# Layer norm's factor and epsilon folded into ScalarE's Square and the sum of squares, with a Newton chain of eight instructions

## The chip, the core and the metric

The kernel runs on one core of one Trainium2 chip. What counts is the time of one launch in device microseconds, as a median over several runs. TensorE (PE) multiplies matrices out of SBUF into PSUM, ScalarE (ACT) applies functions, VectorE (DVE) does elementwise work, reductions and turns, GpSimd (POOL) does elementwise work and issues DMAs, and SyncE (SP) issues DMAs.

## The reference, cut to what matters

128 images of 64 x 64 x 3 go through a tower: a linear lift to 32 channels with a layer norm, four layers of a spectral convolution plus a 1 x 1 convolution, each closed by a layer norm (and a GELU in the first three), a head of three small matmuls, and then an attention and a small mixture of experts over the result. The change touches the five layer norms of the tower alone:

```python
def layer_norm(x, g, b):
    mu = jnp.mean(x, axis=-1, keepdims=True)
    var = jnp.mean((x - mu) ** 2, axis=-1, keepdims=True)
    return (x - mu) * jax.lax.rsqrt(var + EPS) * g + b     # 32 channels, EPS = 1e-5

h = layer_norm(x @ fc0_w + fc0_b, ln0_g, ln0_b)
for i in range(LAYERS):
    x1 = spectral_conv(h, w1, w2)                          # rfft2, 12 x 12 modes twice, irfft2
    x2 = jnp.einsum('bchw,oc->bohw', h, conv_w[i]) + conv_b[i][None, :, None, None]
    h = layer_norm(x1 + x2, ln_g[i], ln_b[i])              # moved to the last axis
    if i < LAYERS - 1:
        h = gelu(h)
```

## The kernel before

The images are worked on in 32 quads of four. One pass over the quads is a stage: the stem (lift, first norm), three passes for the first three layers, and a last one that runs the fourth layer and the head together. `quads` writes the order of all passes, and every engine runs its own `body` over the same sequence of quads, so that the order of the work on each engine is fixed in the code. Semaphores carry the rest.

A quad has four steps k, and each step two units (wh = 0 and 1) of 128 partitions x 512 columns: 16 pixels of 32 channels. The mean over the channels has been taken out of the weights beforehand, so that a unit in PSUM is already centred. Its norm then runs like this:

- ScalarE squares the unit from PSUM into `y_sq[wh]` (`square`, L1174) and copies it into `y_sb` (`keep_y`, L1178). `square` waits until the sum two units back has read its buffer.
- VectorE sums the squares over the 32 channels (`sums`, L1358, 16 sums a partition and unit, into `ss`).
- After two steps (four units, 64 sums a partition) VectorE runs `rsqrt_half`, nine small instructions L1364 to L1380 on 128 x 64 that depend on one another: factor and epsilon (L1364, into `var`), a first guess from the bits of the float (L1366), and two refinements. There are 320 such chains, two in a quad and pass.
- VectorE multiplies the unit by the result (`normed`, L1351); this waits for `NEWTON` steps a chain on the semaphore `norm_step`. TensorE turns the unit (`turn_out`, L936), ScalarE applies gain, bias and GELU (`gelu`, L1190), TensorE turns it back (L945) and ScalarE copies it for the forward transform (`px`, L1183).

Around this, TensorE runs the forward transform (L961, L974), the inverse one (L901, L916), the mixing of modes (L1000) and the 1 x 1 convolution (L924); VectorE turns blocks between the two parts of a transform (`turn_w` L1339, `turn_z` L1333, `turn_modes` L1345). TensorE's L974 and L1000 and VectorE's turns share PSUM banks and wait for one another. In the quads 8 to 23 of a stage ScalarE also multiplies weights by signs (L1208, a strided write, and L1214, a plain one), and GpSimd adds them. In the first and last eight quads GpSimd loads and stores modes and TensorE mixes them. In the stem `take_x` on ScalarE (L1167) copies an input in groups of 12 columns into a buffer with other steps.

All tiles named here lie in one buffer of SBUF and are handed out by `carve` one behind the other; `y_sq` has two of 512 columns, `var` 64. GpSimd sets constants at the start and releases ScalarE, VectorE and TensorE with `const_zero` (L771 to L773).

Of the kernel before, what the change touches and what calls it, by code (L numbers as in the profile page):

```python
# [6 lines left out]
B, HH, WW, CH, LAYERS, M = 128, 64, 64, 32, 4, 12  # L7
# [2 lines left out]
MODES = KX * M  # L10
COMP = 4
EPS = 1e-5
F1, F2 = 128, 64
OCH = 4
ROUNDS = 2 * (CH // OCH)
PARTS = ((0, 4), (4, 3), (7, 3), (10, 3))
LOW_K = 7
RUN = KX * CH
NEWTON = 9
D, E, H = 64, 8, 128  # L20
PAIRS = 8
STEPS = B // 2 // PAIRS
# [4 lines left out]
def vit_tower(nc, x, p, cst, out, scratch):  # L27
    f32, i32, f32r = mybir.dt.float32, mybir.dt.int32, mybir.dt.float32r
    ALU, ACT, AX = mybir.AluOpType, mybir.ActivationFunctionType, mybir.AxisListType
# [3 lines left out]
    with ctx:  # L33
# [3 lines left out]
        def sem(name):  # L37
            return ctx.enter_context(nc.semaphore(name))
# [8 lines left out]
        def carve(n):  # L47
            at = taken[0]
            taken[0] += n
            assert taken[0] <= B * MODES  # L50
            return big[:, at:at + n]
# [1 line left out]
        h_in = [carve(2048) for _ in range(2)]  # L53
        h_new = [carve(2048) for _ in range(2)]
        y_sb = [carve(512) for _ in range(8)]
        y_sq = [carve(512) for _ in range(2)]
        h_px = [carve(512) for _ in range(4)]
        ss, rstd = (carve(128).rearrange("p (j n) -> p j n", j=2) for _ in range(2))
        var, nt = carve(64), carve(64)
        t_w = carve(2048).rearrange("p (j n) -> p j n", j=2)  # L60
        z_first = carve(1024)
        mix_sum = carve(24)
# [73 lines left out]
        def wait(eng, name, value):  # L136

            if isinstance(value, int) and value <= 0:
                return
            which = s[name] if isinstance(name, str) else name  # L140
            eng.wait_ge(which, value + sum(start for other, start in primed if other is which))
# [92 lines left out]
        def keep(n, rows=128):  # L234
# [33 lines left out]
        a = {n: sem("a_" + n) for n in (  # L268
            "const", "in", "h", "nrm", "nrmt", "nrmtc", "q", "k", "v", "qc", "kc", "vc", "s", "d2", "dist", "dm", "p", "pn", "pt",
            "ptc", "at", "atc", "o", "feat", "featt", "feattc", "logit", "ex", "exc", "w", "wt", "wtc", "up", "bc", "g", "gw",  # L270
            "down", "yc", "yt", "out", "stored", "step", "ones", "qb2",
            "split", "fcopy", "wlow")}
# [246 lines left out]
        def attention_vector(dve, newton):  # L519
# [11 lines left out]
            def experts(i, t0, t1):  # L531
                for t in range(t0, t1):
                    dve.wait_ge(a["g"], i * 2 * E + t + 1)
                    dve.wait_ge(a["bc"], i * 2 * E + t + 1)
                    wait(dve, a["down"], i * 2 * E + t - 1)
                    v_.tensor_tensor(hidw[t % 2], hid[t % 2], ps[2][:, :], ALU.mult).then_inc(a["gw"], 1)
# [13 lines left out]
            def attention(it, both):  # L550
# [8 lines left out]
                def norm(dst, src, t):  # L559
# [8 lines left out]
                    if both and t is not None:  # L568
                        experts(it - 1, t + 1, t + 2)
                    v_.tensor_scalar(a_var, a_var, 1.0 / D, EPS, ALU.mult, ALU.add).then_inc(a["step"], 1)  # L570
                    newton(dve, a["step"], it * DVE_STEPS + c[0] + 1, a_rs, a_nt, a_var)
# [195 lines left out]
        def _(pool):  # L767
            for which, start in primed:
                pool.sem_inc(which, start)
            for t in (fc3_w[:, :], fc0_bd, conv_bd[:, :, :], y_kt[:, :, :]):  # L770
                nc.gpsimd.memset(t, 0.0)  # L771
            nc.gpsimd.memset(one_row[:, :], 1.0)
            nc.gpsimd.memset(x_cur, 1.0).then_inc(s["const_zero"], 1)  # L773
            pool.wait_ge(s["const_in"], consts[0])
# [383 lines left out]
        def _(act):  # L1158
            af = nc.scalar.activation
# [11 lines left out]
            def square(unit, wh, of):  # L1171
                act.wait_ge(s["y_done"], unit + 1)
                wait(act, "ss_done", unit - 1)
                af(y_sq[wh], of[:, wh, :], ACT.Square).then_inc(s["sq_done"], 1)  # L1174

            def keep_y(unit, k, wh, of):
                wait(act, "t1_done", unit - 7)
# [38 lines left out]
            def body(n, q, front, back1, back2, nxt, ph, part=None, chunk=None, seq=None, mixed=0, slots=None):  # L1216
# [10 lines left out]
                for k in range(4):  # L1227
# [8 lines left out]
                    if back1 == "head":  # L1236
                        pair = 4 * (n - 1 - LAST) + k
                        v, opening = 2 * pair, isinstance(pair, int) and pair == 0
                        if opening:
                            for j in range(2):  # L1240
                                act.wait_ge(h_stored[j], 16 * LAST)
                            act.wait_ge(s["t2_done"], 8 * LAST)
                        g1(v, 0)
                        if not opening:
                            g2(v - 1, pair - 1, 1, 1)
                        g1(v, 1)
                        if front is not None:
                            square(unit, 0, ps_y)
                            keep_y(unit, k, 0, ps_y)
                        g2(v, pair, 0, 0)  # L1250
                        g1(v + 1, 0)
                        g2(v, pair, 0, 1)
                        g1(v + 1, 1)
                        g2(v + 1, pair, 1, 0)
                        if front is not None:
                            square(unit + 1, 1, ps_y)
                            keep_y(unit + 1, k, 1, ps_y)
                        continue
                    if front in MIXED and back1 in STORED:
                        of = y_of(k % 2, True)  # L1260
                        px(turned - 2, k, 0, 2 * (n - 1) + k // 2)
                        if kind in STORED:
                            gelu(turned, m, kt, 0, kind)
                        if slots is not None and k == 3:
                            sign_w2(ph, q - 8, slots[1], 1)
                        square(unit, 0, of)
                        px(turned - 1, k, 1, 2 * (n - 1) + k // 2)
                        if kind in STORED:
                            gelu(turned + 1, m, kt, 1, kind)
                        keep_y(unit, k, 0, of)  # L1270
                        square(unit + 1, 1, of)
                        keep_y(unit + 1, k, 1, of)
                        if slots is not None and k == 1:
                            sign_w1(ph, q - 8, o, slots[0])
                            sign_w2(ph, q - 8, slots[0], 0)
                        if slots is not None and k == 2:
                            sign_w1(ph, q - 8, o, slots[1])
                        continue
# [23 lines left out]
        def _(dve):  # L1302
            v_ = nc.vector
# [9 lines left out]
            for g in range(4):  # L1313
                r = slice(32 * g, 32 * g + 32)
# [6 lines left out]
            def groups(t):  # L1321
                return t.rearrange("p (a c) -> p a c", c=32)
# [24 lines left out]
            def normed(unit, half, k, wh):  # L1347
                dve.wait_ge(s["y_read"], unit + 1)
                dve.wait_ge(s["norm_step"], NEWTON * (half + 1))
                at = 16 * (2 * (k % 2) + wh)  # L1350
# [4 lines left out]
            def sums(unit, k, wh):  # L1355
                dve.wait_ge(s["sq_done"], unit + 1)
                at = 16 * (2 * (k % 2) + wh)
                v_.tensor_reduce(ss[:, k // 2, at:at + 16], groups(y_sq[wh]), AX.X, ALU.add).then_inc(s["ss_done"], 1)  # L1358

            def rsqrt_half(n, j):  # L1360

                step, at, r, t, v = s["norm_step"], NEWTON * (2 * n + j), rstd[:, j, :], nt[:, :], var[:, :]
                dve.wait_ge(s["ss_done"], 8 * n + 4 * j + 4)
                v_.tensor_scalar(v, ss[:, j, :], 64.0 / 9.0 / CH, 64.0 / 9.0 * EPS, ALU.mult, ALU.add).then_inc(step, 1)  # L1364
                dve.wait_ge(step, at + 1)
                v_.tensor_scalar(r.bitcast(i32), v.bitcast(i32), -0.5, float(0x5F3759DF), ALU.mult, ALU.add).then_inc(step, 1)  # L1366
                dve.wait_ge(step, at + 2)
                v_.tensor_tensor(t, r, r, ALU.mult).then_inc(step, 1)
                dve.wait_ge(step, at + 3)
                v_.tensor_tensor(t, t, v, ALU.mult).then_inc(step, 1)  # L1370
                dve.wait_ge(step, at + 4)
                v_.scalar_tensor_tensor(t, t, -10.0 / 3.0, t, ALU.add, ALU.mult).then_inc(step, 1)
                dve.wait_ge(step, at + 5)
                v_.scalar_tensor_tensor(r, t, 5.0, r, ALU.add, ALU.mult).then_inc(step, 1)
                dve.wait_ge(step, at + 6)
                v_.tensor_tensor(t, r, r, ALU.mult).then_inc(step, 1)
                dve.wait_ge(step, at + 7)
                v_.scalar_tensor_tensor(t, t, -4.5 / 64.0, v, ALU.mult, ALU.mult).then_inc(step, 1)
                dve.wait_ge(step, at + 8)
                v_.scalar_tensor_tensor(r, t, 1.5, r, ALU.add, ALU.mult).then_inc(step, 1)  # L1380

            def mix(part, seq, k, count, of):
# [31 lines left out]
            def body(n, q, front, back1, back2, nxt, ph, part=None, chunk=None, seq=None, mixed=0, slots=None):  # L1414
                for k in range(4):
# [39 lines left out]
                    if front is not None:  # L1455
                        sums(unit, k, 0)
                        if k == 1 and both:
                            turn_modes(n - 2)
                        sums(unit + 1, k, 1)
# [125 lines left out]
```

## Time and profile before

| | |
|---|---|
| median of 3 runs | 5455.23 us (5449.39 to 5459.4) |
| the profiled execution | 5451.53 us, of which the span is 5449.8 us |
| busy: TensorE | 4984.3 us (91%) |
| busy: VectorE | 3838.4 us (70%), 7702 instructions |
| busy: ScalarE | 3866.9 us (71%) |
| busy: GpSimd | 891.3 us (16%) |
| the chain that ended last, by engine | PE 59%, DVE 13%, ACT 12%, issue 11%, DMA 2% |

Busy shares are means over stages that differ. The chain is followed back from the last instruction: at each step to what released it, or to the instruction ahead of it on its engine. "Issue" is time in which an engine waited for nothing that the profile shows. Durations of neighbours on one engine overlap, so what one instruction costs its engine is the time from its start to the next start.

### The profile page before, as it was taken

How to read it: one execution, taken by the hardware profiler on the slowest of the kernel's cores; microseconds unless marked ns; L12 is line 12 of the kernel's file. 1: busy time of each engine (PE TensorE's matmuls, PEld its weight loads, DVE VectorE, ACT ScalarE, POOL GpSimd, SP SyncE). 2: the span in 40 equal slices, each digit the busy share in tenths (PEclk: the TensorE clock that was granted, in tenths of full speed). 3: DMA queues.
4: the chain of work that ended last, by engine and by line, in shares of the span. 5: the costliest groups of instructions: out<-in, count | busy, mean ns of one | idle time of the engine just before them, and what ended most of it. 6: DMA issues, size and time to landing. Idle time of an engine off the chain costs nothing.

```text
span 5449.8 us, 134904 instructions
## 1 busy us (share of the span) xinstructions
PE 4984.3 (91%) x43556; PEld 2874.9 (53%) x43556; DVE 3838.4 (70%) x7702; ACT 3866.9 (71%) x6261; POOL 891.3 (16%) x1359
## 2 busy tenths in 40 slices
PE   5888899999999999999999999999999999768777
PEld 2444567666767666776667734433333333334433
DVE  4888899888989888998888955555455554354454
ACT  5999877888767888777887766677777777523333
POOL 0134221333212332222332200000000000000000
PEclk9999999999999999999999999999999999878888
DMA  1344567677777676776677722311111111000000
GB/s 63 136 144 165 158 204 242 230 236 231 241 236 238 225 241 226 250 247 229 224 241 238 243 82 69 70 47 55 48 51 54 47 54 47 11 4 4 8 8 4
DMA packets 222595, 756.33 MB, mean 139 GB/s; under 512 B 74033, under 2 KB 113202, under 8 KB 156730
## 3 DMA queue, kind: packets, MB, share of 16 engines
q1 hardware_dynamic: 175162, 632.45, 33.9%
q0 software_dynamic: 47104, 119.60, 8.9%
q8 instruction: 194, 3.18, 0.2%
q14 instruction: 135, 1.11, 0.1%
HBM read 397.49 MB, written 354.42 MB: 138 GB/s over the span
## 4 chain that ended last, share of the span: by engine, by line
PE 59%; DVE 13%; ACT 12%; issue 11%; DMA 2%; SPq 1%; ACTq 1%; DVEq 1%; POOL 0%; POOLq 0%
PE ps_y L924 9%; PE ps_t L1030 8%; PE ps_t L936 5%; PE ps_y L916 5%; PE ps_f L924 4%; PE ps_f L1015 4%; PE ps_t L945 4%; ACT big L1174 3%; PE ps_t L1039 2%; PE ps_s L961 2%; ACT big L1183 2%; PE ps_y L1000 2%; DVE big L1358 2%; DVE big L1339 2%; ACT big L1178 2%
## 5 line engine op out<-in xcount | busy, mean ns | idle before, releaser
L1358 DVE TENSOR_REDUCE big<-big 128x16 f32<-128x512 f32 x1280 | 857.0, 680 | 677.2 <-ACT big L1174 674.4
L1351 DVE TENSOR_TENSOR big<-big 128x512 f32<-128x512 f32 x1280 | 886.7, 699 | 32.9 <-DVE big L1380 18.6
L1174 ACT ACTIVATE big<-ps_y 128x512 f32<-128x512 f32 x892 | 550.2, 617 | 470.1 <-PE ps_y L924 417.6
L1190 ACT ACTIVATE big<-ps_t,g_now 128x512 f32<-128x512 f32 x1024 | 823.5, 804 | 7.9 <-PE ps_t L936 7.9
L936 PE MATMUL ps_t<-ident,big 128*128 128x128 f32 x5120 | 793.1, 278 | 30.3 <-DVE big L1351 22.4
L924 PEld LDWEIGHTS ps_y<-conv_now,big 128*128 128x128 f32 x5088 | 617.2, 191 | 362.8 <-issue 362.8
L1183 ACT ACTIVATE big<-ps_t 128x512 f32<-128x512 f32 x1024 | 635.3, 620 | 158.5 <-PE ps_s L961 111.4
L924 PE MATMUL ps_y<-conv_now,big 128*128 128x128 f32 x5088 | 717.9, 284 | 0.0
L936 PEld LDWEIGHTS ps_t<-ident,big 128*128 128x128 f32 x5120 | 572.2, 141 | 275.5 <-issue 233.8
L945 PE MATMUL ps_t<-ident,big 128*128 128x128 f32 x4096 | 634.8, 278 | 70.3 <-ACT big L1183 65.0
L945 PEld LDWEIGHTS ps_t<-ident,big 128*128 128x128 f32 x4096 | 466.0, 142 | 227.5 <-issue 117.1
L1030 PE MATMUL ps_t<-big,fc_w 128*64 128x512 f32 x2048 | 553.0, 618 | 4.2 <-issue 3.3
L1178 ACT ACTIVATE big<-ps_y 128x512 f32<-128x512 f32 x892 | 556.2, 623 | 0.0
L924 PEld LDWEIGHTS ps_f<-conv_now,big 128*128 128x128 f32 x3104 | 375.9, 191 | 141.4 <-issue 141.4
L924 PE MATMUL ps_f<-conv_now,big 128*128 128x128 f32 x3104 | 439.6, 285 | 0.0
L1202 ACT ACTIVATE big<-ps_t,fc_b 128x512 f32<-128x512 f32 x512 | 354.6, 693 | 117.8 <-PE ps_t L1030 117.8
L1174 ACT ACTIVATE big<-ps_f 128x512 f32<-128x512 f32 x388 | 238.3, 614 | 248.0 <-PE ps_f L924 247.9
L1400 DVE COPY w_raw<-ps_t 128x512 f32<-128x512 f32 x256 | 176.9, 691 | 231.5 <-PE ps_t L936 231.5
L1197 ACT ACTIVATE big<-ps_f,fc_b 128x1024 f32<-128x1024 f32 x256 | 286.8, 1120 | 61.5 <-PE ps_s L1021 61.2
L828 POOL COPY x_out<-fw_sb 128x312 f32<-128x312 f32 x256 | 106.7, 447 | 1262.9 <-DVE fw_sb L1345 1227.1
L796 POOL TENSOR_TENSOR wslot<-wslot,w_raw 128x576 f32<-128x576 f32 x128 | 236.3, 1846 | 431.8 <-DVE big L1351 405.6
L819 POOL DMA_DIRECT2D ymodes<-y_st x256 | 154.1, 624 | 862.9 <-DVE y_st L1394 860.0
(197 smaller groups left out, 7619.5 us busy)
## 6 DMA issues: line engine op xcount, KB each, us to landing
hstore<-big SPq DMA_DIRECT2D x256, 1024.0 KB, 4.2
big<-hstore SPq DMA_DIRECT2D x256, 1024.0 KB, 5.3
xmodes<-x_out SPq DMA_DIRECT2D x128, 312.0 KB, 4.4
y_kt<-ymodes SPq DMA_DIRECT2D x512, 78.0 KB
ymodes<-y_st POOLq DMA_DIRECT2D x192, 144.0 KB, 5.7
ymodes<-y_st POOLq DMA_DIRECT2D x64, 192.0 KB, 5.4
mix_room<-xmodes POOLq DMA_DIRECT2D x32, 336.0 KB, 7.3
mix_room<-xmodes POOLq DMA_DIRECT2D x64, 168.0 KB, 9.0
```

Source lines behind the costliest of these rows:

```text
L924: last = mm(y_of(k % 2, both)[:, wh, 128 * b:128 * b + 128], h_in[k // 2][:, at:at + 128], conv_now[:, :], start=False, stop=(b == 3))
L936: last = nc.tensor.transpose(ps_t1[:, 128 * b:128 * b + 128], y_sb[2 * k + wh][:, 128 * b:128 * b + 128], ident[:, :])
L945: last = nc.tensor.transpose(ps_t2[:, 128 * b:128 * b + 128], h_new[k // 2][:, at:at + 128], ident[:, :])
L1030: last = mm(ps_t2[64 * i:64 * i + 64, :], fc2_w[:, :], gelu1[2 * pr + i], start=True, stop=True)
L1174: af(y_sq[wh], of[:, wh, :], ACT.Square).then_inc(s["sq_done"], 1)
L1178: af(y_sb[2 * k + wh], of[:, wh, :], ACT.Copy).then_inc(s["y_read"], 1)
L1183: af(h_px[2 * (k % 2) + wh], ps_t2[:, :], ACT.Copy).then_inc(s["px_done"], 1)
L1190: af(h_new[k // 2][:, at:at + 512], ps_t1[:, :], ACT.Identity if kind == "stem" else ACT.Gelu, bias=g_now[:, 1:2], scale=g_now[:, 0:1]).th ...
L1197: af(h_new[0][:, 1024 * half:1024 * half + 1024], src, ACT.Gelu, bias=fc1_b[:, :]).then_inc(s["g1_done"], 1)
L1202: af(gelu2[2 * wh + pr], ps_t2[:, :], ACT.Gelu, bias=fc2_b[:, :]).then_inc(s["g2_done"], 1)
L1351: v_.tensor_tensor(groups(y_sb[2 * k + wh]), groups(y_sb[2 * k + wh]), rstd[:, k // 2, at:at + 16].unsqueeze(2).to_broadcast([128, 16, 32] ...
L1358: v_.tensor_reduce(ss[:, k // 2, at:at + 16], groups(y_sq[wh]), AX.X, ALU.add).then_inc(s["ss_done"], 1)
```

## The change

The sum of squares no longer gets its factor and its epsilon in an instruction of its own. ScalarE's Square gets a scale, so that each square comes out multiplied by 64 / 9 / 32. Each group of 32 squares gets a 33rd column that holds 64 / 9 x 1e-5, set once by GpSimd at the start; Square writes around it, and the sum runs over 33 columns. The Newton chain then reads `ss` itself, has eight instructions, and `var` is gone.

```diff
+SQ_SCALE = (64.0 / 9.0 / CH) ** 0.5
+SQ_EPS = 64.0 / 9.0 * EPS
-NEWTON = 9
+NEWTON = 8
-        y_sq = [carve(512) for _ in range(2)]
+        y_sq = [carve(528).rearrange("p (a c) -> p a c", c=33) for _ in range(2)]
-        var, nt = carve(64), carve(64)
+        nt = carve(64)
+            for t in y_sq:
+                nc.gpsimd.memset(t[:, :, CH:CH + 1], SQ_EPS)
 def square(unit, wh, of):
-                af(y_sq[wh], of[:, wh, :], ACT.Square).then_inc(s["sq_done"], 1)
+                af(y_sq[wh][:, :, 0:CH], of[:, wh, :].rearrange("p (a c) -> p a c", c=CH), ACT.Square, scale=SQ_SCALE
+                   ).then_inc(s["sq_done"], 1)
 def sums(unit, k, wh):
-                v_.tensor_reduce(ss[:, k // 2, at:at + 16], groups(y_sq[wh]), AX.X, ALU.add).then_inc(s["ss_done"], 1)
+                v_.tensor_reduce(ss[:, k // 2, at:at + 16], y_sq[wh], AX.X, ALU.add).then_inc(s["ss_done"], 1)
 def rsqrt_half(n, j):
-                step, at, r, t, v = s["norm_step"], NEWTON * (2 * n + j), rstd[:, j, :], nt[:, :], var[:, :]
+                step, at, r, t, v = s["norm_step"], NEWTON * (2 * n + j), rstd[:, j, :], nt[:, :], ss[:, j, :]
                 dve.wait_ge(s["ss_done"], 8 * n + 4 * j + 4)
-                v_.tensor_scalar(v, ss[:, j, :], 64.0 / 9.0 / CH, 64.0 / 9.0 * EPS, ALU.mult, ALU.add).then_inc(step, 1)
-                dve.wait_ge(step, at + 1)
                 v_.tensor_scalar(r.bitcast(i32), v.bitcast(i32), -0.5, float(0x5F3759DF), ALU.mult, ALU.add).then_inc(step, 1)
...
```

The other seven instructions of the chain are the same, each with its wait one step lower.

## Rows read from the trace of the kernel before

**Rows 1.** Busy time by stage: stretch, its length, then each engine.

```profile
60.00:660.00 600.00, 489.61 (x4637) 274.04 (x4639) 505.04 (x1066) 546.71 (x993) 166.64 (x246) 0.99 0.42 143
660.00:3150.00 2490.00, 2395.17 (x25793) 1706.57 (x25787) 2183.15 (x4297) 1966.40 (x3446) 696.29 (x1061) 1.00 0.72 234
3150.00:4690.00 1540.00, 1520.12 (x9752) 602.37 (x9750) 792.14 (x1534) 1087.12 (x1494) 26.02 (x43) 1.00 0.18 54
```

The engines stand in the order PE, PEld, DVE, ACT, POOL, and then TensorE's granted clock, the DMA share and GB/s.

**Rows 2.** The chain, its first and last L1364, and one slow one: start, us, what.

```profile
61.49 0.20 DVE big L1364
...
907.49 0.36 DVE big L1364
...
907.87 0.21 DVE big L1366
...
2952.78 0.39 DVE big L1364
```

**Rows 3.** The chain through one quad in the middle of a layer.

```profile
1123.47 0.70 DVE big L1358
1124.19 0.21 DVE big L1364
1124.42 0.21 DVE big L1366
1124.65 0.24 DVE big L1368
...
1129.79 0.34 DVE big L1358
...
1132.47 0.95 PE ps_s L974 x16
...
1138.65 0.04 ACT big L1174
...
1146.74 0.68 ACT big L1174
```

**Rows 4.** VectorE by line and shape: count, busy us, mean ns, idle us before, releaser.

```profile
L1358 DVE TENSOR_REDUCE big<-big 128x16 f32<-128x512 f32 x1280 | 857.0, 680 | 677.2 <-ACT big L1174 674.4
L1364 DVE TENSOR_SCALAR big<-big 128x64 f32<-128x64 f32 x320 | 71.9, 225 | 9.0
L622 DVE TENSOR_REDUCE big<-big 128x64 f32<-128x512 f32 x8 | 5.5, 686 | 0.3
L623 DVE TENSOR_REDUCE big<-big 128x8 f32<-128x64 f32 x8 | 1.8, 220 | 0.3
L1305 DVE MEMSET ps_s<- 128x1024 f32 x1 | 0.9, 912 | 27.6 <-DMA fc_w<-in_tok_fc_w 27.6
```

**Rows 5.** ScalarE by line and shape, the copy of the input.

```profile
L1167 ACT ACTIVATE big<-big 128x192 f32<-128x192 f32 x64 | 21.1, 407 | 0.0
```

**Rows 6.** ScalarE in order of time: start, duration, what; x2 is a pair.

```profile
29.73 0.62 ACT L1167 ACTIVATE big<-big 128x192 f32<-128x192 f32 x2
...
420.79 0.66 ACT L1167 ACTIVATE big<-big 128x192 f32<-128x192 f32 x2
421.29 0.63 ACT L1183 ACTIVATE big<-ps_t 128x512 f32<-128x512 f32 x1
...
425.48 1.41 ACT L1208 ACTIVATE wslot<-w_raw,c_sign 128x576 f32 x1
426.57 0.85 ACT L1214 ACTIVATE w_raw<-w_raw,c_sign 128x576 f32<-128x576 f32 x1
427.20 0.70 ACT L1183 ACTIVATE big<-ps_t 128x512 f32<-128x512 f32 x1
```

**Rows 7.** TensorE's waits, stem and layers: us in total, times, longest.

```profile
PE ps_t L936 <- DVE big L1351: 19.2, 46, 1.3
PE ps_f L1000 <- DVE big L1339: 11.7, 7, 2.0
PE ps_s L974 <- DVE z_second L1333: 20.4, 48, 0.6
```

More of the change, by code:

```diff
@@ L1363, in rsqrt_half @@
                 dve.wait_ge(s["ss_done"], 8 * n + 4 * j + 4)
-                v_.tensor_scalar(v, ss[:, j, :], 64.0 / 9.0 / CH, 64.0 / 9.0 * EPS, ALU.mult, ALU.add).then_inc(step, 1)
+                v_.tensor_scalar(r.bitcast(i32), v.bitcast(i32), -0.5, float(0x5F3759DF), ALU.mult, ALU.add).then_inc(step, 1)
                 dve.wait_ge(step, at + 1)
-                v_.tensor_scalar(r.bitcast(i32), v.bitcast(i32), -0.5, float(0x5F3759DF), ALU.mult, ALU.add).then_inc(step, 1)
+                v_.tensor_tensor(t, r, r, ALU.mult).then_inc(step, 1)
@@ L1367, in rsqrt_half @@
                 dve.wait_ge(step, at + 2)
-                v_.tensor_tensor(t, r, r, ALU.mult).then_inc(step, 1)
[L1369 to L1374, printed above, removed]
+                v_.tensor_tensor(t, t, v, ALU.mult).then_inc(step, 1)
@@ L1375, in rsqrt_half @@
+                dve.wait_ge(step, at + 3)
+                v_.scalar_tensor_tensor(t, t, -10.0 / 3.0, t, ALU.add, ALU.mult).then_inc(step, 1)
+                dve.wait_ge(step, at + 4)
+                v_.scalar_tensor_tensor(r, t, 5.0, r, ALU.add, ALU.mult).then_inc(step, 1)
+                dve.wait_ge(step, at + 5)
+                v_.tensor_tensor(t, r, r, ALU.mult).then_inc(step, 1)
                 dve.wait_ge(step, at + 6)
-                v_.tensor_tensor(t, r, r, ALU.mult).then_inc(step, 1)
+                v_.scalar_tensor_tensor(t, t, -4.5 / 64.0, v, ALU.mult, ALU.mult).then_inc(step, 1)
@@ L1377, in rsqrt_half @@
                 dve.wait_ge(step, at + 7)
-                v_.scalar_tensor_tensor(t, t, -4.5 / 64.0, v, ALU.mult, ALU.mult).then_inc(step, 1)
-                dve.wait_ge(step, at + 8)
                 v_.scalar_tensor_tensor(r, t, 1.5, r, ALU.add, ALU.mult).then_inc(step, 1)
```

## The prediction, made before the kernel was run

> **What bounds the kernel now.** I read four views: the busy time by stage, the chain of work that ended last (listed piece by piece through the whole span), the waits of TensorE, and the groups of VectorE instructions by line and shape. The first is for finding which engine is full in which stage, the second for finding where the edited instructions set the end, and the last two for prices and slack.
>
> The stages differ [rows 1]. In the stem (60 to 660 us) ScalarE is busy 547 of 600 us and VectorE 505. In the three layers in the middle (660 to 3150 us) TensorE is busy 2395 of 2490 us and VectorE 2183. In the head (3150 to 4690 us) TensorE is busy 1520 of 1540 us and VectorE only 792. The attention tail does not run the edited code.
>
> The edited instructions are on the chain only in places. Its listing holds L1364, the instruction that is removed, 80 times out of 320: the first at 61.49 us, the last at 2952.78 us [rows 2]. None is in the head, where VectorE idles half of the time, so the head gives nothing back. I followed each of the 80 to the place where the chain leaves VectorE. In 47 it is the forward transform L974 on TensorE; these lie in the middle quads of a layer, one in each 24 us, where ScalarE also signs weights. In 13 it is the mode mixing L1000 (end of the stem), in 8 the transpose L936 (start of the stem), in 6 the transform L961, in 6 something else. In such a middle quad the reader sees a reduce at 1123.47, L1364 right behind it, the Newton chain, turns and two more reduces on VectorE without a hole, and TensorE taking over at 1132.47 [rows 3].
>
> **The instruction that goes.** Between the start of L1364 and that of L1366 lie 1124.42 - 1124.19 = 0.23 us [rows 3], and that is what one chain loses, since L1366 then starts where L1364 did: both wait for the reduce. Over all 320 L1364 costs 71.9 us of busy time [rows 4], most of it where nothing waits for it. Where the first step is slow (0.36 us at 907.49, with L1366 at 0.21 behind it, [rows 2]), I take the stall to pass to L1366, which becomes the first step and is also a tensor_scalar, so that 0.23 us is saved there too. The other end is that the stall goes with L1364: 0.36 plus 0.02 of issue, 0.15 us more at 6 such places, 0.9 us in all. The tile var goes; every later tile in the buffer moves by 32 columns, which I cost at nothing.
>
> **The reduce that grows.** Each of the 1280 sums reads 33 columns a group, 528 instead of 512. A reduce of 512 takes 686 ns and one of 64 takes 220 ns [rows 4]: 466 / 448 = 1.04 ns a column, so 16 columns cost 0.017 us. Over 1280 that is 21 us of VectorE, less than the 72 us removed. On the chain it counts three times in a middle quad (the first of the three at 1123.47, the last at 1129.79, [rows 3]) and about once in the other places.
>
> **The Square.** Its scale becomes another constant and its output is written in 16 groups of 32 columns with one column skipped behind each. The trace of before has no Square that writes so. The nearest row is L1167, which writes 192 columns in 16 broken groups of 12: two of them took 0.62 us alone, and with 407 ns for one the second began 0.21 us behind the first; that is a third of the 0.63 us which the unbroken L1214 of 576 columns takes from its start to the next start [rows 5, 6]. So the breaks cost nothing there. In the stem the pair lasts 0.50 us until L1183 starts [rows 6], 0.25 us each, 0.04 us above 0.21 for the same 16 groups; this is the upper bound, 40 ns a Square, if none of it is a wait of L1183. A gain I exclude, since the same elements are written. I take 0, by the pair that nothing follows, and keep 0 to 40 ns.
>
> The Trainium skill speaks against this edit (SBUF — State Buffer, the note on cachelines under "Door 1: The DMA port swizzle"): SBUF is accessed in lines of 16 bytes, and an access that crosses into a new line pays. L1208, which strides by a whole row for each element, agrees with it: 1.09 us for 576 columns against 0.63 us for L1214 [rows 6]. By the rule about 7 us of the sum below would be left (13 ns a Square, the lower end of the second rival), by the pair of L1167 all of it.
>
> **The memsets.** Two more small ones run on GpSimd before const_zero is released. VectorE's first wait there, 27.6 us, ends with a DMA [rows 4], so they are covered by the loads; without that cover they would cost less than 1 us, once.
>
> **The sum.** Middle quads: 47 x (0.23 - 3 x 0.017) = 8.4 us. TensorE had idled 20.4 us in 48 such handovers, 0.42 us each [rows 7], over twice the 0.18 us, so its own order is not what comes next. L1000: 13 x (0.23 - 0.017) = 2.8 us; the idle time there is 11.7 us in 7 [rows 7]. L936: 8 x 0.21 = 1.7 us, of which I take half, because ScalarE is nearly full in the stem and becomes the next to be late (the waits at L936 are 19.2 us in 46, [rows 7]). The 12 other places: 2.6 us, half as well, since the slack there is not shown. About 36 reduces on the chain outside these places cost 0.6 us. Together 8.4 + 2.8 + 0.85 + 1.3 - 0.6 = 12.7 us. The profiled execution took 5451.5 us for a span of 5449.8 us, 3.7 us under the median of the runs shown, 5455.2 us. From 5451.5 the sum gives 5438.8 us; I predict for the median, 5455.2 - 12.7 = 5442.5 us.
>
> **The rivals.**
> 1. Another path comes last. ScalarE in the stem, or the DMA waits at the layers' borders, take back half and more of the gain, and 3 to 9 us are left: 5446 to 5452 us. For it: with 95 us of idle time in 2490, TensorE is close to its own limit in the layers [rows 1]. Against it: the slack of 0.42 us at 48 handovers.
> 2. The broken write costs. On the chain lie four Squares in each middle quad (the first at 1138.65, the last at 1146.74, [rows 3]), 188 in all, and at most the 256 of the stem, where ScalarE sets the pace: 444. At L1208's price of (1.09 - 0.63) / 576 = 0.0008 us for each column written elsewhere, one more for each of 16 groups is 13 ns a Square, 5.7 us, and the time is 5448 us; at the upper bound of 40 ns it is 17.8 us, and the time 5460 us. The gain is gone at 12.7 / 444 = 29 ns.
> 3. Slower: Square pays L1208's price for every column. That is 512 x 0.0008 = 0.41 us a Square. In the stem 256 x 0.41 = 105 us meet 53 us of idle time on ScalarE; in the 47 middle quads four on the chain are 1.6 us each, 77 us. The time would be 5455 + 52 + 77 - 13 = about 5571 us. It decides from 53 ns a Square on, where 444 Squares eat the gain and 0.2% besides. Against it: the groups here are 32 columns of unbroken writes, not single ones.
> 4. The change does not do what it says: a reduce over groups of 33 runs worse than its column count, say 0.08 us instead of 0.017. Three on the chain of a middle quad then eat 0.24 us and the gain is gone: about 5455 us. Against it: the groups of 33 lie back to back, so the reads have no gap.
>
> **How the numbers follow.** 0.2% is 10.9 us, about what a measurement of this kernel can tell from no change. Forecast (10 to 16 us less) 0.53, rival 1 0.25, rival 2 0.12, rival 3 0.04, rival 4 0.06. Faster by over 0.2%: 0.50, most of the forecast's share. Within 0.2%: 0.43, from the forecast's lower edge and rivals 1, 2 and 4. Slower: 0.07, rival 3 and the ends of 2 and 4. The range goes from 5434 us, where all 14.9 us of handover gains count and the median falls as low as before's lower runs, to 5456 us, which takes in rivals 1 and 4 and the lower part of rival 2.
>
> **What would show it.** In the profile after: 320 instructions fewer on VectorE and L1366's counterpart right behind the reduce; the reduce at some 697 ns; the Square at the same mean as before to within 10 ns, and as far ahead of the copy behind it as now; each middle quad 0.18 us shorter; the head unchanged to within 1 us. A Square that is over 29 ns dearer, or a middle quad that keeps its length although the chain got shorter, makes the prediction wrong.

## The result, and the profile after

The median after is 5430.79 us (six runs, 5427.2 to 5436.58), beside 5450.68 us (six runs, 5445.99 to 5459.4) of the kernel before on the same chip: 19.9 us less. The ratio is 0.9961, with a 95% interval of 0.9949 to 0.9974. So the sign was forecast, but the time lies below the range's lower end of 5434 us. The forecast had started from a base of 5455.2 us, the median of the three runs shown then; with three more it is 4.5 us lower. The profiled execution took 5430.78 us, of which the span is 5429.1 us, 20.7 us less than before.

In the kernel after, the lines of the prediction have moved a little: the Square is L1178, the sum L1363, the chain's first step L1369, the product L1356, and TensorE's L936, L974 and L1000 are L940, L978 and L1004.

The page of after, busy time by engine and the shares of the chain that ended last:

```profile
PE 4977.4 (92%) x43556; PEld 2869.5 (53%) x43556; DVE 3785.1 (70%) x7382; ACT 3867.6 (71%) x6261; POOL 891.4 (16%) x1361
...
PE 68%; ACT 11%; issue 9%; DVE 8%; DMA 1%; SPq 1%; ACTq 1%; DVEq 0%; POOL 0%; POOLq 0%
```

VectorE has 320 instructions and 53 us fewer. Its share of the chain fell from 13% to 8%, TensorE's rose from 59% to 68%: in after, TensorE's own order of work sets the end in more places.

The stages of after, with the columns of [rows 1]:

```profile
60.00:660.00 600.00, 492.92 (x4686) 275.19 (x4686) 502.93 (x1024) 551.61 (x1002) 169.90 (x251) 1.00 0.42 145
660.00:3150.00 2490.00, 2404.76 (x25880) 1707.97 (x25880) 2147.88 (x4094) 1971.03 (x3450) 693.76 (x1058) 1.00 0.72 234
3150.00:4690.00 1540.00, 1517.91 (x9710) 599.61 (x9706) 782.08 (x1469) 1092.44 (x1499) 25.20 (x41) 1.00 0.18 54
```

The sixth number shows what I had passed over: TensorE's granted clock in the stem is now 1.00, where [rows 1] had 0.99.

The edited operations, after by line and shape (count, busy us, mean ns, idle before, releaser):

```profile
L1363 DVE TENSOR_REDUCE big<-big 128x16 f32<-128x528 f32 x1280 | 881.6, 698 | 709.6 <-ACT big L1178 707.2
...
L1369 DVE TENSOR_SCALAR big<-big 128x64 int32<-128x64 int32 x320 | 68.2, 213 | 8.9
...
L1178 ACT ACTIVATE big<-ps_y 128x512 f32<-128x512 f32 x892 | 550.8, 617 | 469.0 <-PE ps_y L928 417.5 <-PE ps_y L894 45.3 <-DVE big L1363 1.4
```

The same view of before, the Square:

```profile
L1174 ACT ACTIVATE big<-ps_y 128x512 f32<-128x512 f32 x892 | 550.2, 617 | 470.1 <-PE ps_y L924 417.6 <-PE ps_y L890 47.4
```

The sum went from 680 to 698 ns, the Square stayed at 617. The new first step has a mean of 213 ns and 8.9 us of idle time ahead of it, nearly the 9.0 us that L1364 had [rows 4].

ScalarE of after in order of time (start, us, what), a Square and the copy behind it:

```profile
417.04 0.62 ACT L1178 ACTIVATE big<-ps_y 128x512 f32<-128x512 f32 x1
417.52 0.63 ACT L1183 ACTIVATE big<-ps_y 128x512 f32<-128x512 f32 x1
```

The copy starts 0.48 us behind the Square, as before (422.43 and 422.91 us there).

VectorE of after in order of time, in a middle quad:

```profile
1111.82 0.70 DVE L1363 TENSOR_REDUCE big<-big 128x16 f32<-128x528 f32 x1 [1.43 <-ACT big L1178]
1112.56 0.20 DVE L1369 TENSOR_SCALAR big<-big 128x64 int32<-128x64 int32 x1
1112.79 0.22 DVE L1371 TENSOR_TENSOR big<-big 128x64 f32<-128x64 f32 x1
```

The guess from the bits stands right behind the sum, and 0.23 us later comes the next step. So the prices of the step, the sum and the Square came out. What did not is how much shows in the time.

**Where the time went.** I laid the starts of the 320 chains of after beside those of before. After leads by 3.0 us at quad 23 (late in the stem), by 10.6 us at quad 32 (the stem's end), by 20.8 us at the end of the third layer, and by hardly more through the head (21.0). In quads 23 to 32 the lead grows by 0.21 us a chain on the path, as forecast, but between them in three single steps of 1.5 to 1.8 us. Those lie where before's granted clock falls and after's doesn't. In before such a fall looks like this, TensorE in order of time, idle time and releaser in brackets:

```profile
652.04 0.60 PE L936 MATMUL ps_t<-ident,big 128*128 128x128 f32 x4
654.67 0.90 PE L1000 MATMUL ps_f<-wslot,mix_room 128*32 128x128 f32 x24 [2.03 <-DVE big L1339]
655.50 0.94 PE L945 MATMUL ps_t<-ident,big 128*128 128x128 f32 x4
656.23 1.06 PE L936 MATMUL ps_t<-ident,big 128*128 128x128 f32 x4
657.22 2.06 PE L890 MATMUL ps_y<-big 49*128 49x512 f32 x4
```

And the same stretch of before in windows of 1 us: stretch, length, TensorE's busy time, granted clock, DMA share, GB/s:

```profile
654.00:655.00 1.00, 0.33 (x12) 1.00 0.31 131
655.00:656.00 1.00, 1.00 (x27) 0.87 0.95 393
656.00:657.00 1.00, 1.00 (x7) 0.50 1.11 451
657.00:658.00 1.00, 1.00 (x4) 0.50 0.92 283
658.00:659.00 1.00, 1.00 (x4) 0.50 0.97 298
659.00:660.00 1.00, 1.00 (x29) 0.93 0.66 139
660.00:661.00 1.00, 1.00 (x20) 1.00 0.67 150
```

TensorE waits 2.03 us for VectorE's turn and then works without a break, and its clock is at 0.50 (1.2 instead of 2.4 GHz) from late in the first busy microsecond on. Four matmuls of L890 last 2.06 us instead of 1.13. Summed over the rows, 0.13 + 3 x 0.50 + 0.07 = 1.70 us of full clock are lost.

Before 760 us the profiled execution of before has six such falls (at 212, 632, 656, 680, 704 and 727 us), that of after two (628 and 696 us). By windows of 24 us, one a quad, with the same columns, before:

```profile
624.00:648.00 24.00, 20.61 (x241) 0.93 0.52 181
648.00:672.00 24.00, 20.56 (x234) 0.93 0.67 181
672.00:696.00 24.00, 20.61 (x255) 0.93 0.43 147
696.00:720.00 24.00, 20.56 (x237) 0.93 0.66 166
720.00:744.00 24.00, 20.60 (x239) 0.93 0.45 158
```

And after:

```profile
624.00:648.00 24.00, 21.03 (x239) 0.93 0.39 135
648.00:672.00 24.00, 19.56 (x237) 1.00 0.68 185
672.00:696.00 24.00, 19.98 (x276) 1.00 0.44 149
696.00:720.00 24.00, 21.24 (x248) 0.93 0.75 198
720.00:744.00 24.00, 22.00 (x253) 1.00 0.66 226
```

A row at 0.93 holds one fall: 0.07 x 24 = 1.7 us. Over the whole tower the clock lost 20.5 us in before and 13.7 us in after, so 6.8 of the 20.7 us are clock. The other 13.9 us I call the path's: what the shorter chain gives where the end waits for it. I had forecast 12.7.

Most of the waits at the mixing are still there, only shorter. TensorE of after in order of time, a handover without a fall:

```profile
670.62 0.60 PE L940 MATMUL ps_t<-ident,big 128*128 128x128 f32 x4
673.04 1.55 PE L1004 MATMUL ps_f<-wslot,mix_room 128*32 128x128 f32 x48 [1.81 <-DVE big L1344]
674.52 0.66 PE L949 MATMUL ps_t<-ident,big 128*128 128x128 f32 x4
...
675.54 1.13 PE L894 MATMUL ps_y<-big 49*128 49x512 f32 x4
```

The wait is 1.81 us, and L894 runs its four matmuls in 1.13 us. Length alone does not decide: in after two waits of 1.82 us were followed by a fall, and two more of 1.82 us (at 582 and 605 us) and those of 2.12, 1.81 and 1.55 us by none. In before, of seven waits of 2.03 us at the mixing, the two at 586 and 608 us were followed by none.

### The profile page after: what moved, and what is told of

It reads as the page before. It is cut to its first block, busy times and chain, and to the rows that moved or that the text cites. A ratio compares the mean times of both kernels' runs of the same rounds, so it can differ in the third digit from the quotient of the medians.

```text
span 5429.1 us, 134338 instructions
## 1 busy us (share of the span) xinstructions
PE 4977.4 (92%) x43556; PEld 2869.5 (53%) x43556; DVE 3785.1 (70%) x7382; ACT 3867.6 (71%) x6261; POOL 891.4 (16%) x1361
## 4 chain that ended last, share of the span: by engine, by line
PE 68%; ACT 11%; issue 9%; DVE 8%; DMA 1%; SPq 1%; ACTq 1%; DVEq 0%; POOL 0%; POOLq 0%
PE ps_y L928 10%; PE ps_t L1034 8%; PE ps_t L940 7%; PE ps_y L920 5%; PE ps_t L949 5%; PE ps_f L928 5%; PE ps_f L1019 4%; PE ps_s L965 3%; ACT big L1178 2%; PE ps_t L1043 2%; PE ps_y L1004 2%; PE ps_s L905 2%; ACT big L1188 2%; PE ps_t L354 2%; PE ps_s L978 2%
## 5 line engine op out<-in xcount | busy, mean ns | idle before, releaser
L1363 DVE TENSOR_REDUCE big<-big 128x16 f32<-128x528 f32 x1280 | 881.6, 698 | 709.6 <-ACT big L1178 707.2
L1356 DVE TENSOR_TENSOR big<-big 128x512 f32<-128x512 f32 x1280 | 875.5, 690 | 33.0 <-DVE big L1383 19.2
L1178 ACT ACTIVATE big<-ps_y 128x512 f32<-128x512 f32 x892 | 550.8, 617 | 469.0 <-PE ps_y L928 417.5
L940 PE MATMUL ps_t<-ident,big 128*128 128x128 f32 x5120 | 791.3, 277 | 22.0 <-DVE big L1356 10.8
L940 PEld LDWEIGHTS ps_t<-ident,big 128*128 128x128 f32 x5120 | 570.6, 141 | 266.9 <-issue 232.1
L1178 ACT ACTIVATE big<-ps_f 128x512 f32<-128x512 f32 x388 | 238.3, 614 | 241.1 <-PE ps_f L928 241.0
```

Of the source, the lines that this page charges most:

```text
L940: last = nc.tensor.transpose(ps_t1[:, 128 * b:128 * b + 128], y_sb[2 * k + wh][:, 128 * b:128 * b + 128], ident[:, :])
L1178: af(y_sq[wh][:, :, 0:CH], of[:, wh, :].rearrange("p (a c) -> p a c", c=CH), ACT.Square, scale=SQ_SCALE).then_inc(s["sq_done"], 1)
L1356: v_.tensor_tensor(groups(y_sb[2 * k + wh]), groups(y_sb[2 * k + wh]), rstd[:, k // 2, at:at + 16].unsqueeze(2).to_broadcast([128, 16, 32] ...
L1363: v_.tensor_reduce(ss[:, k // 2, at:at + 16], y_sq[wh], AX.X, ALU.add).then_inc(s["ss_done"], 1)
```

## The experiments

The kernels before and after differ in the chain's length, the Square's shape and the sum's length. Theory A: the chain's length alone makes the gain, part of it through the path and part through TensorE's clock. Its rivals: the new Square or the 33 columns bring or cost something themselves; the gain is a count of 0.23 us for each chain on the path, and the falls of the clock are chance or without effect.

**Nine instructions with the new Square and sum.** In after, a copy goes ahead of the chain (`NEWTON = 9`, `var` is back):

```diff
+                v_.tensor_scalar(var[:, :], v, 1.0, 0.0, ALU.mult, ALU.add).then_inc(step, 1)
+                dve.wait_ge(step, at + 1)
+                at, v = at + 1, var[:, :]
```

> The changed kernel with a ninth instruction put back at the head of each Newton chain: a plain copy of the sums, of the form that was removed. Square's strided write, its scale and the sums over 33 columns stay. Theory A (the whole gain is the shorter chain, directly and by the TensorE slowdowns that it avoids): the gain is gone and the longer sums show, 210 on the chain by 0.017 us, so 5451 + 3 = 5454 us, with five or more dips of TensorE's granted clock in the profile between 200 and 740 us, as before the change. Theory B (the scale, the moved tiles or the column itself bring something): under 5445 us.

Measured: 5456.99 us, 1.0006 (0.9996 to 1.0015) times the kernel before. Without the shorter chain the change brings nothing. The Square, the scale and the 33 columns are not where the gain comes from, nor do they cost anything that this can tell. Before 760 us this kernel has nine falls, three more than before, and its chains at quad 32 start 5.2 us later than before's: 3 x 1.7 = 5.1.

**Eight instructions without the 33rd column.** Square writes 512 columns in one piece; epsilon is left out of the computation.

```diff
+        y_sq = [carve(512) for _ in range(2)]
+                af(y_sq[wh], of[:, wh, :], ACT.Square, scale=SQ_SCALE).then_inc(s["sq_done"], 1)
+                v_.tensor_reduce(ss[:, k // 2, at:at + 16], groups(y_sq[wh]), AX.X, ALU.add).then_inc(s["ss_done"], 1)
```

> The changed kernel without the 33rd column: Square writes 512 columns without gaps, the sums run over 32 columns; the epsilon is left out of the norm. Scale and chain of eight stay. If the sums on the chain cost what their length says, up to 210 x 0.017 = 3.5 us are gained, 5427 us. If the chain has left VectorE, as the profile after the change suggests (TensorE 68% of it against 59%), nothing is gained: 5430 to 5431 us.

Measured: 5426.83 us (four runs, 5420.82 to 5437.41), 0.9949 (0.9932 to 0.9965). That is 26.7 us under before on its chip, where after is 19.9 us under its own, but the intervals overlap, so by the times the price of the sum's 16 columns is only bounded: from nothing to some 23 us by the ends of the two intervals, and by the upper end of the first experiment's (0.15%) to 8, where the prediction's 0.017 us for each sum on the path comes to 3. The starts of the chains show it more closely: quads 40 to 56 are 0.16 us shorter each than before's here, and 0.12 us in after. So, by one execution of each, the 33rd column costs 0.04 us in such a middle quad, where the prediction took 3 x 0.017 = 0.05.

**Eight instructions in one part alone.** `rsqrt_half` gets an argument; with it the copy of the first experiment is made, and without it the last instruction counts two steps. The shorter chain then runs in the stem alone, or in all but the stem:

```diff
+            def rsqrt_half(n, j, nine=False):
+                if nine:
+                    v_.tensor_scalar(var[:, :], v, 1.0, 0.0, ALU.mult, ALU.add).then_inc(step, 1)
...
+                v_.scalar_tensor_tensor(r, t, 1.5, r, ALU.add, ALU.mult).then_inc(step, 1 if nine else 2)
...
+                    rsqrt_half(n, k // 2, front != "stem")
```

(With `front == "stem"` in the second one.)

> Chains of eight instructions in the stem alone; in the layers and the head a ninth, a plain copy, stands at the head of each chain. Comparing the starts of the 320 chains in the two profiles, 10.3 us of 20.8 had been gained by the end of the stem. So theory A: 5451 - 10 + 2 (longer sums in the layers) = 5443 us. The prediction's count, 1.7 + 2.8 us there: 5448 us.

> The counterpart: nine instructions in the stem, eight from the first layer on. Theory A: the 10.5 us that were gained behind the stem remain, 5451 - 10.5 + 1 = 5441 us, and five or more dips of TensorE's granted clock lie between 200 and 740 us, as before the change. The prediction's count, 8.4 us in the middle quads and about 1 besides: 5442 us; so this one tells the size of the layers' share, and with the run of the stem alone whether the two add up to 20 us.

Measured: in the stem alone 5450.89 us, 0.9998 (0.9988 to 1.0008); in the rest alone 5443.42 us, 0.998 (0.9971 to 0.999). From the nine instructions of the first experiment the stem's part is 5456.99 - 5450.89 = 6.1 us and the rest's 13.6 us. The first fits the prediction's count, 5448 us, within its interval, and misses theory A's number by 8 us: falls did go, from nine to three before 760 us, but the total loss of clock fell only from 23.9 to 17.1 us, and the layers behind, still with nine, did not keep the rest. In the second, nine falls lie before 760 us, as expected with nine instructions there, and its time fits both counts, 5441 and 5442 us. Together the parts give 19.7 us, where both at once give 5456.99 - 5430.79 = 26.2 by the medians, and 24.5 by the ratios to before. With intervals of some 5 us to either side of each ratio, the times don't show whether the parts add up.

The profiles show more, one execution each. I compare the starts of the last chains, at the head's end, because the attention behind it, which no edit touches, differs by up to 11 us between the profiles. Against nine instructions everywhere:

| eight instructions in | lead at the head's end, us | of it clock | path |
|---|---|---|---|
| the stem alone | 9.0 | 6.8 | 2.1 |
| the rest alone | 10.5 | -1.7 (more was lost) | 12.2 |
| both (after) | 25.7 | 10.2 | 15.4 |

The path's parts, 2.1 + 12.2 = 14.3 us, come near the 15.4 of both; what the parts lack is mostly clock. So most of the stem's gain is clock, and most of the path's gain lies in the layers, as the prediction had it (0.85 + 2.8 us in the stem and about 9.1 in the layers, with the longer sums taken off).

**Ten instructions.** The copy of the first experiment is made twice.

> The changed kernel with two plain copies of the sums at the head of each chain: ten instructions in place of eight, 33 columns. Against nine (5457 us) the path grows by 80 chains or more of 0.23 us, 18 us, so 5475 us if the chain is longer on the path than before and the clock falls as often as with nine (seven times between 200 and 740 us). If the falls grow in number with the chain, as between eight and nine, another 7 us come on top: 5482 us.

Measured: 5488.25 us, 1.0069 (1.0052 to 1.0085), 31 us more than with nine. Both numbers expected were too low. The clock lost 29.0 us in this profile and 23.9 with nine, so 5 of the 31 us are clock, and 26 are path. From nine to eight (with the new Square and sum in both) the medians differ by 26.2 us, the clock's losses by 23.9 - 13.7 = 10.2, and 16 are path. The starts of the chains at the head's end say 28 and 15. So an instruction of the chain costs more path as the tenth than as the ninth, and the price falls as other paths come last in its place. A count of places on the path, which I had made on one kernel, holds for small steps around that kernel alone.

**TensorE kept busy in the wait.** In the stem, two matmuls whose result nobody reads go ahead of the mixing, to hold the clock where the falls lie. They are added to the kernel before and to the one after:

```diff
                     if visit is not None and front == "stem":
+                        wait(pe, "y_read", 2 * (4 * n + k) - 1)
+                        for _ in range(2):
+                            mm(ps_y[:, 0, :], ident[:, :], conv_bd[:, :, :].rearrange("p l o -> p (l o)"), start=True, stop=True)
                         mix(*visit, ps_f, 0)
```

> The kernel before, with two matmuls of 128 x 512 put on TensorE ahead of each mode mixing in the last eight quads of the stem, where it otherwise waits 2.03 us for VectorE's turn and its granted clock then falls to half; their result is overwritten and used by nothing. Clock theory (of the 10.5 us gained by the end of the stem, about 7 are four falls of the clock that no longer come, at 1.5 to 1.8 us each): the five falls between 620 and 740 us are gone, and the time is 5 x 1.7 = 8.5 us lower, about 5444 us. Rival (the falls cost nothing, since TensorE waits for others there, and the gain is all the path's): 5451 us or, if the two matmuls delay the mixing, more.

> The same two matmuls in the changed kernel, which has two falls of the clock in that stretch. Clock theory: both go, 2 x 1.7 = 3.4 us, about 5427 us; against the kernel before with the two matmuls the change is then worth 17 us at most and about 13 to 15 us, which is near the predicted 12.7 us of the path, since the clock is the same in both. Rival: the distance between the two stays at 20 us or more.

Measured: on before 5451.91 us, 1.0003 (0.9993 to 1.0012); on after 5436.17 us, 0.9973 (0.9963 to 0.9983). The falls are gone (one is left before 760 us in either), and the time is not better: on before it is the rival's, on after it is above both. The distance between the two is 15.7 us, where the clock theory had 13 to 15 and the rival 20 or more. TensorE of the first, in order of time:

```profile
631.63 1.98 PE L1069 MATMUL ps_y<-conv_bd,ident 128*128 128x512 f32 x4
633.54 0.90 PE L1000 MATMUL ps_f<-wslot,mix_room 128*32 128x128 f32 x24
```

The added matmuls took 1.98 us, and L1000 follows them without an idle time: they ended after the turn, and by the starts of the chains each quad lost 0.6 to 1.0 us there. What the clock gave, the mixing paid. The time of this experiment says nothing on the price of a fall.

**The same with one matmul.** `range(1)` instead of `range(2)`.

> The kernel before with one matmul of 128 x 512 ahead of each mode mixing in the stem instead of two. Two took 1.98 us and ended after VectorE's turn, so the mixing came later and what the clock gave back was paid again; one takes about 1 us and ends ahead of it. Clock theory: if one is enough to hold the clock, the five falls between 620 and 740 us go and nothing is delayed: 5 x 1.7 = 8.5 us less, 5443 us. Rival (the falls cost nothing on the path): no difference, 5451 us, though the falls are gone. If the falls stay, the run says nothing on the price.

> The same one matmul in the changed kernel. Clock theory: its two falls in that stretch go, 3.4 us less, 5427 us, and the distance to the kernel before with one matmul is the path alone, 13 to 15 us. Rival: the distance stays at 20 us.

Measured: on before 5439.4 us (11 runs), 0.9981 (0.9972 to 0.999); on after 5421.77 us (five runs, 5420.07 to 5426.02), 0.9953 (0.9939 to 0.9967). TensorE of the first, in order of time:

```profile
629.35 1.12 PE L1069 MATMUL ps_y<-conv_bd,ident 128*128 128x512 f32 x2
631.24 0.90 PE L1000 MATMUL ps_f<-wslot,mix_room 128*32 128x128 f32 x24 [0.77 <-DVE big L1342]
...
633.09 1.13 PE L890 MATMUL ps_y<-big 49*128 49x512 f32 x4
```

And its windows, with the columns of before's:

```profile
624.00:648.00 24.00, 22.69 (x272) 1.00 0.52 181
648.00:672.00 24.00, 22.68 (x254) 1.00 0.68 184
672.00:696.00 24.00, 22.68 (x266) 1.00 0.42 143
```

Now the added work ends ahead of the turn at the first of a quad's two mixings (0.77 us are still waited; at the second, L1000 follows it without an idle time), L890 takes 1.13 us instead of 2.06, and the rows stand at 1.00. Before, with its chain untouched, gains 5448.7 - 5439.4 = 9.3 us, for 5 x 1.7 = 8.5 expected from five falls fewer before 760 us; since one more fall came further on, the profiles' losses of clock differ by 20.5 - 13.7 = 6.8 us. In the quad shown, the turn that the mixing waits for ends no earlier than in before (the mixing starts at 631.24 us, there at 630.88), so the gain is the clock's. The starts of the chains gain 1.3 to 1.6 us on before's in each of the five quads whose fall is gone, and 6.1 us of that are left at quad 32, of 8.5 by the clock's rows. So sparing a fall gives most of what its rows show, and it reaches the end of the kernel.

After with the matmul has the lowest median of this study, 26.9 us below before's on the same chip; against after without it the intervals of the ratios overlap, 0.9953 and 0.9961. The distance between the two kernels with the matmul is 17.6 us by the medians and 19.4 by the profiles' spans, above the 13 to 15 us that were expected. Of it 5.1 us are clock elsewhere: before with the matmul still has three falls, at 170, 1587 and 1594 us, and after with it has none ahead of 3100 us. So 12.5 us (14.3 by the spans) are left for the path, about the number expected for it.

**Both kernels once more.** Unchanged, one profile each.

> The kernel before, unchanged, for a second profile: is the number of falls of TensorE's granted clock before 760 us a property of the kernel (6 again, or within one of it) or chance of one execution (any number from 2 to 9)? And does the single wait of 2.0 us of a sign multiplication for its weights, at 2541 us in the first profile, come again? Clock theory: 5 to 7 falls, 1.7 us each. The wait: not again.

> The changed kernel, unchanged, for a second profile. Clock theory: 2 to 4 falls before 760 us, as the three kernels with eight instructions in the stem have shown (2, 3, 4). Rival (chance): as many as before the change.

Measured: 5447.81 us (span 5446.1 us) and 5431.81 us (span 5430.1 us). Before has its six falls again, at the same places to within 2 us; after has four (107, 629, 697 and 721 us). The falls of before are no chance of one execution; after has fewer of them, and not the same number each time. Of the 16.0 us between the spans 20.5 - 18.8 = 1.7 us are clock here and 14.3 us are path. One more execution of before on this chip took 5455.53 us, 7.7 us longer than the profiled one, so the 16.0 us of this single pair are no measure of the whole gain; its use is in the parts.

This pair was also for a wait of ScalarE for a DMA. In the first profile of before, ScalarE in order of time has one such row:

```profile
2542.58 1.31 ACT L1208 ACTIVATE wslot<-w_raw,c_sign 128x576 f32 x1 [2.00 <-DMA w_raw<-in_tok_w2r]
```

After's first profile has none, and in one step at this place its lead grows by 1.9 us. In the second profile of before, by line, idle us and releaser at the end:

```profile
L1208 ACT ACTIVATE wslot<-w_raw,c_sign 128x576 f32 x128 | 174.1, 1360 | 3.3 <-DMA w_raw<-in_tok_w2r 3.3
```

In the second profile of after:

```profile
L1213 ACT ACTIVATE wslot<-w_raw,c_sign 128x576 f32 x128 | 174.4, 1363 | 2.8 <-DMA w_raw<-in_tok_w2r 2.8
```

Both kernels can have it, against what was expected. So about 2 us of the first pair's 20.7 belong to the execution, not to the change.

## Why the prediction was right and wrong

| where | predicted, us | profiled pair, us | of it clock | of it a DMA's chance |
|---|---|---|---|---|
| stem to quad 23 | 0.85 | 3.0 | 1.7 | |
| quads 23 to 32 | 2.8 | 7.5 | 5.1 | |
| layers 1 to 3 | about 9.1 | 10.2 | 0 | about 2 |
| head | 0 | 0 | 0 | |
| sum | 12.7 | 20.7 | 6.8 | about 2 |

**The prices were right.** A step of the chain is 0.23 us from start to start, as taken. The sum grew by 18 ns for 17 predicted. The Square costs 0 ns more, and the copy behind it starts after the same 0.48 us. So rivals 2 and 3 are out. By the Trainium skill (SBUF — State Buffer, the note on cachelines under "Door 1") an access that crosses into a new line pays; 16 breaks of four bytes cost nothing measurable here, 617 ns against 617, and the measurement decides. Rival 4 is out with the 698 ns, and the change as a whole does what it says. The stall at the first step passed to its successor only in part: the first step had a mean of 225 ns and the second 204 ns, and the new first step has 213; 57 of the 320 first steps took over 300 ns before, 31 do now. The prediction's other end for this, 0.9 us, is small beside the rest. The head's chains start 20.8 to 21.0 us earlier from beginning to end, so it gives nothing.

**Outside the clock the sum was nearly right.** Without the clock and the DMA the pair gives 20.7 - 6.8 - 2 = 11.9 us, and the second pair, where the DMA's wait is in both, 14.3 us. The sum said 12.7.

**One term was too large.** The middle quads gained 0.12 us each in the first two layers and 0.17 in the third, in both profiled pairs, instead of 0.18 (quads 40 to 56: 16 quads, 1.91 us). That makes some 6.4 us of the 8.4. The reason that I gave, an idle time of 0.42 us at L974, measured slack against TensorE's own order but not against the other work of that order. The chain of waits of after, start, us, what, in a middle quad:

```profile
1117.53 0.92 PE ps_s L905 x4
1118.56 0.08 DVE big L1356
1119.16 1.25 DVE z_second L1338
1120.66 0.95 PE ps_s L978 x16
```

It now comes out of L905, TensorE's inverse transform, into the turn, and no longer down the Newton chain: in this listing the chain's first step stands 42 times instead of 80. TensorE's waits (us in total, times, longest; L940 and L1004 from 60 to 660 us, L978 from 660 to 3150 us) show the same:

```profile
PE ps_t L940 <- DVE big L1356: 8.8, 20, 1.0
...
PE ps_f L1004 <- DVE big L1344: 10.5, 7, 2.1
...
PE ps_s L978 <- DVE z_second L1338: 12.6, 43, 0.8
```

At L978 43 waits are left, 12.6 us instead of 20.4 [rows 7]. Rival 1 is thus right for part of the middle quads, where another path came last before the whole 0.18 us were given back. That the layers as a whole came near their number (some 8 us without the DMA) means that the other places gave some 2 us, where the sum had 1.3 - 0.6 = 0.7; that these two errors nearly cancel is luck. The three layers gave 2.9, 1.2 and 6.2 us in the first pair (the last with the DMA) and 2.0, 4.6 and 4.7 in the second, so how the gain divides among them differs from one execution to the next.

**The base was too high and one term was missing; it took both to put the time below the range.** Between the forecast of 5442.5 us and the measured 5430.8 lie 11.7 us. Of these 4.5 are the base: before's median over six runs is 5450.7 us, not 5455.2. The other 7.2 are the gain, 19.9 us where the sum had 12.7. With either error alone the time would lie inside the range, at 5455.2 - 19.9 = 5435.3 or 5450.7 - 12.7 = 5438.0 us.

In the sum, the step that failed is the term at L1000: I read its 11.7 us of idle time in 7 waits as slack that 0.21 us a chain would come out of, and no more. That row ends at 660 us, while the mixing goes on to 745; in whole there are 12 such waits of 20.0 us. And it holds a second thing. Five of the seven waits of 2.03 us there are each followed by 1.7 us of lost clock, and where the shorter chain shortens the wait, in some of the quads the fall is spared too. From quad 23 to 32 after gained 7.5 us where the sum had 2.8, and 5.1 of them are clock. The sixth fall, at 212 us, belongs to the term at L936. Before and then after, TensorE in order of time:

```profile
210.80 0.66 PE L936 MATMUL ps_t<-ident,big 128*128 128x128 f32 x4 [0.95 <-DVE big L1351]
```

```profile
209.41 0.66 PE L940 MATMUL ps_t<-ident,big 128*128 128x128 f32 x4 [0.74 <-DVE big L1356]
```

The first is followed by a fall, the second by none. No rival of mine had the clock in it, though [rows 1] gave 0.99 for its first stretch, which is some 5 us in 600, three falls. In the two profiled pairs the clock's part of the gain was 6.8 and 1.7 us. The path gave 13.9 and 14.3 us there, so of the 19.9 us between the medians some 6 us are left for the clock; this is an estimate from two pairs of executions.

The Trainium skill (TensorE: Matmul & The Clock Gate, Part 1) says that a gate passes half of the clock's pulses after TensorE was idle and all of them once it is busy, and that the same kernel can meet this differently from run to run. The traces agree with both: the clock is at 0.50 from about 1 us behind a wait of 2.03 us, and one execution of after has two falls before 760 us, another four.

**What stays open.** Which of the waits is followed by a fall: 0.95 us at L936 was once, 1.82 us at the mixing was twice and was not twice, 2.12 us was not. And why the kernel with nine instructions and the new Square has nine falls where before, with the same chain length, has six.

## What to carry to other kernels

Read the granted clock in windows as short as one turn of the loop wherever TensorE waits for a microsecond or two: stretch means of 0.99 and 1.00 hid six falls of 1.7 us each before 760 us. A change that shortens such a wait can give back more than the wait, and a change that lengthens it can cost more; a matmul that nobody reads, put into the wait, held the clock here; one that ended before the wait did gained, and two that outlasted it did not. A count of places on the path prices a small step alone: here the tenth instruction of a chain cost 26 to 28 us of path, the ninth 15 to 16, and in the middle quads of two layers the gain ended after 0.12 of 0.18 us because another path was that close. And take the base from as many runs as the result will have: three runs put it 4.5 us too high here, more than a third of the forecast gain.

## What the runs showed of the hardware that was not expected

Each fall of the clock seen at the end of the stem costs the same 1.7 us, and in two executions of before the six falls come at the same places to within 2 us, so it belongs to the program there. One added matmul (two records, 1.12 us together) kept the clock at 1.00 through all those quads. And ScalarE writes 16 runs of 32 columns, each starting four bytes further off than in one piece, as fast as one run of 512: 617 ns against 617 from `ps_y`.
